# Complex-valued attention in fp32: score products in groups of 16 batch rows, and weight sums made once by VectorE and kept in device memory

## What was changed

The score goes in groups of 16 batch rows: 64 columns of weights, 128 moving columns, four tiles of the array, half as many matmuls. A score step then fills eight banks instead of four, and stands ahead of all "qk" tiles of the next head pair on every engine. The sums of interaction and measurement weights are made by VectorE while the query and key weights are merged: SP loads each weight once more for it, VectorE adds, ScalarE stores the sum to device memory, and SP loads it from there for each use. GpSimd adds no weights any more. ScalarE, VectorE and GpSimd also count tiles in the new numbers (GQ = 4 groups of GB = 4).

```diff
-TB = 8
+TB = 16
 NJ = 32 // TB
-SUBS = B // TB
+GB = 512 // (2 * N * TB)
+GQ = G // GB
 DW = 3
-AHEAD = 2
...
-        steps += [("qk", c, 0, 0)]
         if c:
             steps += [("score", c - 1)]
-        steps += [("qk", c, 0, 1)]
+        steps += [("qk", c, 0, 0), ("qk", c, 0, 1)]
...
-def evictions_first(steps):
-
-    out = list(steps)
-    for c in range(1, C):
-        i = out.index(("score", c - 1))
-        assert out[i - 1] == ("qk", c, 0, 0)
-        out[i - 1], out[i] = out[i], out[i - 1]
-    return out
...
+    sums_at = {("M", 0, e, n): [e * N + n] for e in range(2) for n in range(N)}
+    sums_at[("M", 0, 1, N - 1)] += [8, 9]
...
+        later = [R1[:, c * 4096 + 2048:(c + 1) * 4096] for c in range(C)]
+        raw = [later[0], later[1], later[3]]
+        dwt = [later[2][:, 1024 * j:1024 * (j + 1)] for j in range(2)]
...
+        def unit_loaded(eng, u):
+            n = unit_at[u]
+            eng.wait_ge(sem(f"dw{n % DW}"), 16 * (n // DW + 1))
+
+        def sums_out(eng):
+            for j in range(2):
+                eng.wait_ge(sem(f"dw_out{j}"), 16 * 5)
...
+            def to_add(u):
+
+                if u == 8:
+                    sp.wait_ge(sem("sum_ready"), 7)
+                    sp.dma_start(raw[2], mr).then_inc(sem("raw2"), 16)
+                    sp.dma_start(raw[0], mi).then_inc(sem("raw0"), 16)
+                    return
+                if u >= 2:
+                    sp.wait_ge(sem("sum_ready"), u - 1)
+                sp.dma_start(raw[u % 2], wint[:, u // 2, u % 2, :]).then_inc(sem(f"raw{u % 2}"), 16)
+
+            def sums(u):
+                n = unit_at[u]
+                if n >= DW:
+                    old = units[n - DW]
+                    full(sp, ("meas", 1, old[1], 2) if old[0] == "meas" else (*old, 0))
+                else:
+                    full(sp, ("mix", C - 1, 1, 1, 1))
+                    sums_out(sp)
+                sp.dma_start(unit(u), dwd[sum_of(u)]).then_inc(sem(f"dw{n % DW}"), 16)
+
             for n, ld in enumerate(loads):
+                if ld == ("Wt", 1, 1):
+                    full(sp, ("V", N - 1, BT - 1, 1))
+                    values_out(sp)
+                    to_add(0)
+                    to_add(1)
+                if ld == ("Wo", 0, 0):
+                    for u in range(2, 9):
+                        to_add(u)
+                if ld[0] == "Wint":
+                    sums(("inter", *ld[1:]))
+                if ld == ("M", 0):
+                    for op in range(2):
+                        sums(("meas", op))
...
+                    for gq in range(GQ):
                         for x in range(2):
-                            begin(("score", c, gh, x))
-                        for g in range(8):
+                            begin(("score", c, gq, x))
+                        for g in range(GB):
                             for p_ in range(2):
                                 for x in range(2):
                                     rows_ = slice(64 * x, 64 * x + 64)
                                     for j in range(NJ):
-                                        at = ((gh * 8 + g) * NJ + j) * 32
-                                        mm = pe.matmul(bank(("score", c, gh, x))[32 * j:32 * j + 32, g * 64:(g + 1) * 64],
-                                                       KK[rows_, p_, at:at + 32], QQ[rows_, p_:p_ + 2, at:at + 32],
+                                        at = ((gq * GB + g) * NJ + j) * N * TB
+                                        mm = pe.matmul(bank(("score", c, gq, x))[j * N * TB:(j + 1) * N * TB, g * 2 * N * TB:(g + 1) * 2 * N * TB],
+                                                       KK[rows_, p_, at:at + N * TB], QQ[rows_, p_:p_ + 2, at:at + N * TB],
                                                        start=p_ == 0, stop=p_ == 1)
-                                    if g == 7 and p_ == 1:
+                                    if g == GB - 1 and p_ == 1:
                                         mm.then_inc(sem("tile_full"), 1)
                 if s == "turn":
                     (c,) = a
                     key = ("turn", c)
                     begin(key)
-                    pe.wait_ge(sem("diag_ready"), 4 * (c + 1))
...
+                    if (t, e, n) == (1, 0, 0):
+                        sums_out(act)
                     act.activation(Mq[:, :, t, e, n, 0, :], bank(key).rearrange("p (c f) -> p c f", c=C), ACT.Copy).then_inc(sem("m_by_act"), 1)
+                for u in sums_at.get(st, ()):
+                    act.wait_ge(sem("sum_ready"), u + 1)
+                    act.dma_start(dwd[u], dwt[u % 2]).then_inc(sem(f"dw_out{u % 2}"), 16)
...
+                for u in sums_at.get(st, ()):
+                    if u >= 2:
+                        dve.wait_ge(sem(f"dw_out{u % 2}"), 16 * (u // 2))
+                    if u < 8:
+                        dve.wait_ge(sem(f"raw{u % 2}"), 16 * (u // 2 + 1))
+                        w = raw[u % 2].rearrange("p (n r f) -> p n r f", n=2, r=2)
+                        part = [w[:, :, 0], w[:, :, 1]]
+                    else:
+                        dve.wait_ge(sem("raw2"), 16)
+                        dve.wait_ge(sem("raw0"), 16 * 5)
+                        part = [z.rearrange("p (k o) -> p k o", k=KD)[:, :, (u - 8) * 256:(u - 7) * 256] for z in (raw[2], raw[0])]
+                    dve.tensor_tensor(dwt[u % 2].rearrange("p (a f) -> p a f", a=part[0].shape[1]), part[0], part[1], ALU.add).then_inc(sem("sum_ready"), 1)
                 if s == "qk":
...
-                pool.tensor_tensor(unit(u).rearrange("p (a f) -> p a f", a=part[0].shape[1]), part[0], part[1], ALU.add).then_inc(sem("dw_ready"), 1)
...
-                    if np_ == 0:
-                        derive_upto(unit_at[("inter", h, 0, 0)])
-                if s == "inter":
-                    h, et, np_ = a
-                    if (h, et, np_) == (1, KD - 1, 1):
-                        derive_upto(len(units) - 1)
-                    else:
-                        derive_upto(min(unit_at[st] + AHEAD, unit_at[("inter", h, KD - 1, 1)]))
...
+    dwd = nc.dram_tensor("weight_sums", (10, P, 1024), F32, kind="Internal").ap()
```

More of the change, by code:

```diff
@@ L144, in tiles_of @@
     if s == "score":
-        return [(("score", *a, gh, x), "sq_ready", 1) for gh in range(2) for x in range(2)]
+        return [(("score", *a, gq, x), "sq_ready", 1) for gq in range(GQ) for x in range(2)]
     if s == "turn":
@@ L182, in splits_in_order, with build @@
     return order + [("Wt", t, e, j) for t in range(2) for e in range(2) for j in range(2)]
-def build(nc, out, vd, zd, xT, w1, w2r, w2i, wk, wq, wv, b2, wo, wint, mr, mi, wp, cols, rows, ident, mask, strength):
+def build(nc, out, vd, zd, dwd, xT, w1, w2r, w2i, wk, wq, wv, b2, wo, wint, mr, mi, wp, cols, rows, ident, mask, strength):
     head, tail = front(), back()
     steps = head + tail
-    evictions = evictions_first(head) + tail
-    number, emptied, counts, last_tile = {}, {}, {}, {}
+    number, emptied, counts = {}, {}, {}
     for st in steps:
-        for key, _, _ in tiles_of(st):
+        for key, sem, k in tiles_of(st):
             number[key] = len(number)
-            last_tile[st] = number[key]
-    for st in evictions:
-        for key, sem, k in tiles_of(st):
             counts[sem] = counts.get(sem, 0) + k
@@ L404, in unit, with sum_of @@
             return dw[:, unit_at[u] % DW, :]
+        def sum_of(u):
+            return u[1] + 8 if u[0] == "meas" else 2 * u[2] + u[3]
+        def unit_loaded(eng, u):
[4 more added lines that the diff above has]
+                eng.wait_ge(sem(f"dw_out{j}"), 16 * 5)
         block = ctx.enter_context(nc.Block())
@@ L430, in _ @@
                         full(sp, ("inter", old[1], old[2], old[3], 2))
-                        sp.wait_ge(sem("dw_ready"), unit_at[("inter", *old[1:])] + 1)
                 if ld == ("Wo", 0, 0):
@@ L466, in measure @@
                 if q == 2 and h == 0:
-                    pe.wait_ge(sem("dw_ready"), unit_at[("meas", op)] + 1)
+                    unit_loaded(pe, ("meas", op))
                 for k in ks:
@@ L559, in _ @@
                     read_of(pe, ("qk", c, 1, N - 1, 1))
-                    for gh in range(2):
+                    for gq in range(GQ):
                         for x in range(2):
-                            begin(("score", c, gh, x))
-                        for g in range(8):
+                            begin(("score", c, gq, x))
+                        for g in range(GB):
                             for p_ in range(2):
@@ L577, in _ @@
                     begin(key)
-                    pe.wait_ge(sem("diag_ready"), 4 * (c + 1))
+                    pe.wait_ge(sem("diag_ready"), 2 * GQ * (c + 1))
                     pe.transpose(bank(key)[:, 0:P], diag[:, c, :], idn[:]).then_inc(sem("tile_full"), 1)
@@ L630, in _ @@
                         if q == 0:
-                            pe.wait_ge(sem("dw_ready"), unit_at[st] + 1)
```

(44 more changed lines are left out.)

## What the kernel has to compute

```python
B, IN, HID, D, N, OUT, H = 512, 256, 256, 512, 4, 512, 8     # HD = 64
sr, si = enc(er_...), enc(ei_...)              # (B, N, D): h @ W2.T + b2
qr, kr, vr = (heads(sr @ W.T + b) ...)         # (B, H, N, HD); qi, ki, vi from si
ar = einsum('bhnd,bhmd->bhnm', qr, kr) + einsum('bhnd,bhmd->bhnm', qi, ki)
ai = einsum('bhnd,bhmd->bhnm', qi, kr) - einsum('bhnd,bhmd->bhnm', qr, ki)
w = softmax(sqrt(ar**2 + ai**2 + 1e-8) * HD**-0.5, -1)
out_r, out_i = w @ vr, w @ vi                  # per batch row and head
attn_r, attn_i = out_r @ Wo_r.T + bo_r, out_i @ Wo_i.T + bo_i
R = einsum('bnd,ned->bne', attn_r, int_Wr) - einsum('bnd,ned->bne', attn_i, int_Wi)
I = einsum('bnd,ned->bne', attn_r, int_Wi) + einsum('bnd,ned->bne', attn_i, int_Wr)
# f = cos(phase between R, I of i and j) * strength; superpose, normalise
mr = sup_r @ meas_Mr.T - sup_i @ meas_Mi.T;  mi = sup_r @ meas_Mi.T + sup_i @ meas_Mr.T
out = gelu(ln(sqrt(mr**2 + mi**2) @ post_W.T + post_b))
```

## The kernel as it stood

| | |
|---|---|
| time, median of 3 runs | 880.18 us (870.64 to 880.7) |
| the profiled execution: its own time, and its span | 875.88 us, 873.8 us |
| TensorE busy | 731.2 us (84%) |
| VectorE busy | 451.8 us (52%) |
| ScalarE busy | 198.8 us (23%) |
| GpSimd busy | 184.1 us (21%) |
| chain that ended last, by engine | PE 57%, DVE 29%, issue 7% |
| TensorE's waits ahead of its "qk" matmuls (line 454) for ScalarE's line 762, for VectorE's line 981 | 5.2 us, 4.8 us |
| stretch 252.9 to 274.7 us (the first score): TensorE busy, granted clock, DMA share | 7.67 us, 0.60, 0.80 |
| stretch 301.1 to 320 us (the second): the same | 11.65 us, 0.73, 0.02 |
| stretch 350 to 370 us (within the third): the same | 7.57 us, 0.50, 0.33 |
| stretch 600 to 640 us: TensorE busy, VectorE busy | 33.53 us, 38.64 us |
| stretch 680 to 720 us: the same | 40.00 us, 29.98 us |

### One profiled run, no edit

One profiled execution on the slowest core, in us unless ns is written; L12 is line 12 of the kernel. 1 busy time (PEld: TensorE's weight loads), 2 busy tenths in 40 slices (PEclk: granted clock), 3 DMA queues, 4 the chain that ended last, 5 costly groups with the idle time before them and its releaser, 6 DMA issues.

```text
span 873.8 us, 11743 instructions
## 1 busy us (share of the span) xinstructions
PE 731.2 (84%) x5192; PEld 564.4 (65%) x5192; DVE 451.8 (52%) x542; ACT 198.8 (23%) x262; POOL 184.1 (21%) x96
## 2 busy tenths in 40 slices
PE   5999999999975976387899899996798999854482
PEld 4768888888864755267864488873346888743451
DVE  4244331121211331243822116999987599999977
ACT  3361111211322442132310002121110202021033
POOL 4431222012424242202010032201002221303142
PEclk9999999999985979586899999997999999886787
DMA  5455240000053005330030133320002623100011
GB/s 210 145 197 214 97 169 1 1 0 1 1 122 74 1 3 130 66 145 3 1 97 1 45 115 118 109 97 0 1 1 102 210 84 117 66 1 0 0 37 48
DMA packets 13914, 61.72 MB, mean 71 GB/s; under 512 B 1564, under 2 KB 3740, under 8 KB 9384
## 3 DMA queue, kind: packets, MB, share of 16 engines
q1 hardware_dynamic: 7800, 43.92, 15.9%
q10 hardware_dynamic: 5392, 14.17, 4.4%
q0 software_dynamic: 672, 2.88, 1.1%
HBM read 51.52 MB, written 9.45 MB: 70 GB/s over the span
## 4 chain that ended last, share of the span: by engine, by line
PE 57%; DVE 29%; issue 7%; ACT 3%; POOL 2%; DMA 1%; SPq 0%; POOLq 0%; DVEq 0%; ACTq 0%
PE bank L454 31%; PE bank L615 10%; PE bank L636 7%; PE bank L569 3%; DVE R L385 3%; PE bank L598 3%; DVE R L1092 2%; DVE R L1073 2%; DVE R L1080 2%; DVE R L1079 2%; PE bank L528 2%; DVE R L1072 2%; DVE R L1075 2%; DVE R L892 2%; DVE R L1090 1%
## 5 line engine op out<-in xcount | busy, mean ns | idle before, releaser
L454 PE MATMUL bank<-R_split 128*128 128x512 f32 x1008 | 244.1, 404 | 7.9 <-ACT R L762 3.5
L454 PEld LDWEIGHTS bank<-R_split 128*128 128x128 f32 x1008 | 195.8, 196 | 53.1 <-issue 9.6
L615 PE MATMUL bank<-R,ring 64*128 64x512 f32 x512 | 116.9, 615 | 15.2 <-DVE R L1049 7.3
L636 PE MATMUL bank<-R,ring 128*128 128x256 f32 x512 | 113.1, 379 | 0.0
L636 PEld LDWEIGHTS bank<-R,ring 128*128 128x128 f32 x512 | 97.3, 190 | 13.2
L1183 POOL TENSOR_TENSOR R<-ring 128x1024 f32<-128x1024 f32 x18 | 49.9, 2777 | 256.1 <-DMA ring<-in_wint 237.6
L615 PEld LDWEIGHTS bank<-R,ring 64*128 64x128 f32 x512 | 53.5, 196 | 77.4 <-issue 76.0
L1196 POOL TENSOR_TENSOR R_split<-ring,R_split 128x1024 fp32r<-128x1024 f32 x20 | 47.1, 2384 | 130.2 <-ACT R_split L691 130.2
L475 PE MATMUL bank<-R,ring 128*128 128x256 f32 x128 | 37.2, 454 | 36.9 <-DVE R L401 22.2
L569 PE MATMUL bank<-R 64*32 64x64 f32 x2048 | 30.0, 279 | 43.5 <-issue 42.6
L636 PE MATMUL bank<-R 128*128 128x256 f32 x256 | 59.8, 388 | 4.9 <-issue 4.9
(11 more groups left out here) (142 smaller groups left out, 820.7 us busy)
## 6 DMA issues: line engine op xcount, KB each, us to landing
ring<-in_wint SPq DMA_DIRECT2D x16, 1024.0 KB, 4.9
values<-R ACTq DMA_DIRECT2D x16, 512.0 KB, 2.6
R<-values SPq DMA_DIRECT2D x8, 1024.0 KB, 15.3
ring<-in_wo SPq DMA_DIRECT2D x4, 1024.0 KB, 6.1
ring<-in_w2r SPq DMA_DIRECT2D x2, 1024.0 KB, 5.2
ring<-in_wv SPq DMA_DIRECT2D x2, 1024.0 KB, 6.1
ring<-in_w2i SPq DMA_DIRECT2D x2, 1024.0 KB, 7.2
R<-value_bias ACTq DMA_DIRECT2D x2, 1024.0 KB, 5.7
```

Of the source, the lines that this page charges most:

```text
L454: mm = pe.matmul(dst, lhs[x], rhs[y], start=start and n == 0, stop=stop and n == 2)
L615: mm = pe.matmul(bank(("attn_out", h, np_, et, r)), w[rows_, c % 2, x, et * P:(et + 1) * P], MX[h][rows_, c, x, np_ * 512:(np_ + 1) * 512] ...
L636: mm = pe.matmul(bank(key)[:, n * HB:(n + 1) * HB], lhs, rhs, start=k == 0, stop=k == KD - 1)
```

## Expected

The prediction took instruction supply to bound the score step and VectorE to be the longest path behind the attention: 878 - 26 (front) - 15 (behind the attention) + 2 (late evictions) = 839 us, range 820 to 858.

## On the chip

The edit saved 7.9% of the run time.

The kernel with the change took 809.38 us (median of four runs, 807.88 to 810.19), against 880.44 us before in the same job (870.64 to 881.08). The ratio is 0.9215, 95% interval 0.9149 to 0.9281. The profiled execution has a span of 808.4 us, against 873.8. Of these 65.4 us, 45.4 lie ahead of the first interaction product (it starts at 455.57 us instead of 501.01) and 20.0 behind it.

A forecast was written before the change was run, and what follows sets the result against it.

The forecast's parts named there:

- the four score steps: Score steps, about 73 us before: half as many matmuls, 8 to 12 us each, about 43 us together, 30 us saved.
- waits behind the scores: Query and key tiles behind each score: next queries and keys no longer stand ahead of it, some 10 us saved.
- new waits for evictions: At the scores: three of them now wait for the last evictions, about 2 us each, 6 us lost.
- VectorE's delay behind the last score: Last score step: doubled evicted score tiles delay VectorE's spreading of the probabilities, 8 us lost.
- the stage of merged weights: Merging of key and query weights: ten additions, loads and stores fit there; 2 us charged for late evictions.
- behind the attention: VectorE's chain behind the attention: all eighteen GpSimd sums go; 17 us of stretching, 15 counted as TensorE becomes limit in places.
- The way to no gain: ScalarE and VectorE wait, TensorE loses 20 us, wider score matmuls last as long as gaps: about 872 us; within 2%: 0.08.

## Looking back

### Why the prediction was wrong on the size and right on its two mechanisms

The forecast was 839 us, range 820 to 858; measured were 809.38 us. The direction and the two mechanisms held: the supply of instructions that holds up the score, and GpSimd's sums that stretch VectorE's operations. But the forecast was 30 us too long. It counted 39 us saved; in the profiled executions 65.4 were saved. The other 3 us of the 30 lie in the points of comparison: the forecast began from 878 us, the profiled executions took 875.88 and 810.19. By steps, in microseconds saved (a minus is a loss; the steps are rounded and add up to 65.7):

| step | forecast | measured |
|---|---|---|
| the four score steps | 30 | 36.5 |
| waits behind the scores | 10 | 10.0 |
| new waits for evictions | -6 | -2.7 |
| a higher granted clock behind the scores | nothing | 8.9 |
| VectorE's delay behind the last score | -8 | -5.5 |
| the stage of merged weights | -2 | -1.5 |
| behind the attention | 15 | 20.0 |

**The main cause.** The score step of before was held up by the supply of instructions to TensorE, and half as many matmuls with twice the columns took nearly all of that hold away. TensorE is busy for 7 to 9 us a step in both kernels. Before, a first burst of 118 to 196 matmuls and then every 128 were followed by idle time in which nothing was awaited: 1.4 to 2.3 us in quiet stretches, 5.4 to 7.8 us while the value loads filled the DMA engines. Such idle time fell from 42.6 us to 4.8 us. Three runs show it. With groups of 8 put back alone, the kernel took 850.17 us, and this idle time was 47.9 us. With the tiles, banks and evictions of after, but each score matmul cut in two, it took 849.06 us, with 36.1 us of it. With groups of 8 and the value loads moved off the first and third score step, it took 825.71 us, 24.5 us less than with groups of 8 alone. So neither the order of the steps nor the shape of the tiles is the cause. Of the 71 us by which the kernel became faster (880.44 to 809.38), the size of the groups is worth some 41 us, the sums some 20. (These runs and the kernel after were measured in two jobs, in which the kernel before took 875.45 and 880.44 us; a difference from 809.38 us can be off by some microseconds.)

The Trainium skill, "Runtime: NRT & Kernel Launch", section "Instruction fetch mechanics", says that the sequencer fetches instructions through a DMA queue of its own in blocks of 16 KiB, 256 instructions. By that, the trace agrees: 41 packets of 16.3 KB before and 33 after, for 2,048 instructions fewer, and bursts of 128 matmuls with 128 weight loads. The same section says that this fetch is hidden, because instructions are dispatched more slowly than they are filled in. Here the measurement decides otherwise: with 14 to 16 ns to a matmul and its weight load (128 in 1.8 to 2.0 us) a block was used up 1.4 us or more before TensorE went on, in the kernel before.

**The granted clock: put at nothing, and the largest miss.** The prediction left TensorE's clock out. Before, TensorE was idle for 14 of the 21.7 us of the first score step, and the granted clock was 0.60 there; after, it was 1.00, the upper of its two levels (2.4 GHz) throughout. Figures in between are means of a stretch. The work behind a score ran slower too. The first 24 key and query matmuls behind each of three scores took 8.1, 7.5 and 9.0 us of TensorE's time at granted clocks of 0.71, 0.77 and 0.59, where 24 others took 5.6: 7.8 us lost. After, the first 48 took 11.18, 11.19 and 12.53 us at 1.00, 1.00 and 0.88, where 48 others took 11.04: 1.8 us lost. The first 64 matmuls of "mix" (the step that multiplies the probabilities with the values), behind the last score, took 7.41 us at 1.00 instead of 10.05 at 0.72, the next 64 took 9.76 instead of 10.05. Together that is 8.9 us. The size of the groups has its part in it: with groups of 8 put back alone, the 48 matmuls behind the first score took 13.34 us at a granted clock of 0.83.

**The score steps: mis-sized.** The prediction gave 8 to 12 us a step, 43 in all; they took 36.1 us. Before they took 72.6, so 36.5 us were saved, and not 30. It left too much room for the gaps that stay. A block of 128 matmuls now occupies TensorE for 3.6 us instead of about 2, and there are half as many blocks. The first step had one gap, of 0.53 us, the third one of 4.31 us, the others none.

**Waits around the score: one right, one charged too much.** The waits of the key and query tiles behind the scores, 10.0 us before, went as forecast, and they were gone with groups of 8 put back alone too, so the order removed them. The new wait for evictions is 0.89 us a score, not 2. The evictions hide behind the tiles of queries and keys, as forecast. The new order alone wasn't tried by itself. With groups of 8, the order and the sums together saved 25 us (850.17 for 875.45 in the same job), and the sums are worth about 20 of them, which leaves the order some 5.

**The last step: charged too much.** 8 us were taken off because the doubled score tiles delay VectorE ahead of "mix". The mechanism is there: TensorE waits 8.97 us for VectorE's copy instead of 3.46, 5.5 more. The whole stretch from the end of the last score to the first interaction product grew by only 2.6 us (98.2 for 95.6), as the clock gave 2.9 us back. With groups of 8 put back alone, the same stretch took 92.9 us, 5.3 less than after.

**The sums behind the attention: the mechanism right, the size 5 us short.** With GpSimd making them again the kernel took 830.61 us, 21 us more than after. A VectorE operation that meets a GpSimd sum takes 3.79 instead of 1.76 us, or 3.26 instead of 1.23. The chain of before held about 17 us of such stretching, as forecast. The forecast took 2 of it off, because TensorE would become the limit in places. Instead TensorE gave 3 us more: in the second half its 144 interaction matmuls took 31.33 instead of 33.02 us, and the 128 matmuls of the output projection that the chain goes through took 29.4 instead of 30.7. The Trainium skill, "SBUF — State Buffer", section "SBUF: two separate sides", says that a VectorE operation with two inputs in SBUF and a GpSimd one exclude each other on a shared pair of ports, and that the second waits for the first to end. The trace agrees: before, the sum ran from 547.70 to 550.77 us, VectorE's operation started at 548.60 and took 3.79 us, that is 2.2 us to the sum's end and then 1.6, nearly its own 1.76.

**The stage of merged weights: nearly right, for another reason.** 2 us were charged for the added loads, sums and stores. TensorE was busy without a pause in both kernels, up to the first score, for 129.7 us after and 128.2 before over the same work, with a DMA share of 0.38 instead of 0.04. The 1.5 us lie in one run of 96 matmuls, which took 22.07 us at a granted clock of 1.00 before and 23.63 at 0.93 after. With groups of 8 put back alone, where the sums are made once as in the kernel after, one such run took 22.07 us again. With GpSimd making the sums the first score began at 249.46 us, after at 249.90. So the ten sums, of 1.22 us each, cost next to nothing.

**The way to no gain.** It held that the wide matmuls might take as long as the gaps had, and that TensorE would lose 20 us to memory traffic while merging. Neither came about: a wide score step keeps TensorE busy for 7.3 to 8.6 us, and 1.5 us were lost while merging.

### What to carry to other kernels

When an engine shows idle time that waits for nothing, at even distances of instructions, count the instructions: fewer and larger ones may cost next to nothing on the array and take nearly the whole gap away (here 31.1 us busy instead of 30.0, and 8.6 us idle instead of 43.5), even where they multiply more that is thrown away. Such gaps grow when bulk loads run at the same time, so look at the DMA share of the same stretch; where the instruction count can't fall, moving the loads out of the stretch gives back part of it (24.5 of 41 us here). A weight-only result that a second engine makes again and again beside a busy VectorE is worth making once, in a stage where VectorE and the DMA engines have room.

### What was not expected of the hardware

- Gaps in the supply of instructions can cost twice. TensorE's granted clock was 0.59 to 0.80 in the score steps of before, in which it was idle for 43 to 69% of the time. With groups of 8 put back alone, the key and query matmuls behind the first score ran at 0.83, 2.2 us longer for 48 of them. Not every gap does it: with the wide matmuls cut in two, TensorE was busy for 8.38 of 12.7 us in the second score step, and 1.00 was granted.
- While data packets kept the 16 DMA engines busy (101.4%), the gap in which a single instruction packet of 16.3 KB arrived lasted 7.3 us, and gaps of this kind 5.4 to 7.8 us; without such loads they were 1.4 to 2.4 us.
- Halving the moving columns from 128 to 64 at the same tiles, with twice the matmuls, did not keep the array's time. Where the clock was full it rose from 7.3 to 8.4 us a step. In the steps beside the value loads it was 12.0 to 12.3 us at a granted clock of 0.66 to 0.68, against 7.4 and 8.6 us of the wide form at 1.00 and 0.85.
